# Group norms from running sums, and one matmul for the time step, in a four-layer mixing kernel

## The chip, the cores and the metric

One NeuronCore of a Trainium2 chip runs the whole program. The metric is device time in microseconds (us). The engines are TensorE (PE, with its weight loads as PEld), VectorE (DVE), ScalarE (ACT), GpSimd (POOL) and SyncE (SP), which issues most of the DMAs. They run side by side and wait for each other only by semaphores.

## The reference

Input `x` is 32 samples of 96 channels of 32 x 32 pixels. Four layers are applied, each as `x = x + layer(norm(x))`, with a group norm of its own over groups of three channels:

```
pooled = mean(x); routing = sigmoid(pooled @ rw.T + rb)     # layer 0: 3x3 convolution whose weights
y = conv3x3(x, (routing @ expert_weight))                   #   are mixed per sample from 8 experts
xs = [rows, columns, rows reversed, columns reversed]       # layer 1: selective scan in 4 directions
dts, B, C = split(x_proj @ xs, [6, 16, 16])                 #   rank 6, 16 states
delta = softplus(dt_proj @ dts + bias)
h = exp(delta * A) * h + (delta * x) * B                    #   over 1024 time steps
y = sum over states of h * C, plus x * D
y = gelu(batchnorm(conv1x1([x, max of shifted x - x])))     # layer 2: max over a cross of shifts
y = fractional Fourier mixing of 24 channels                # layer 3
group norm: (x - mean) / sqrt(var + 1e-5) over 3 channels x 1024 pixels
softplus(t) = max(t, 0) + log(1 + exp(-|t|))
```

## The kernel before

Layers 0 to 2 run in one loop over samples, `layers_0_to_2`; layer 3 (`layer_3`) runs after it on all samples and is the same in both versions.

The scan of one sample is cut into 48 units. A unit is one of 16 states for one of three blocks of 32 channels; its 128 partitions are four directions times 32 channels, its 1024 columns are time. For each unit GpSimd forms the input product (`inputs`, line 733), ScalarE the decay into PSUM (`decays`, line 690), VectorE runs the recurrence (`scan`, line 958), then the state is multiplied by C (`weigh`), on GpSimd for 22 of the odd units (line 741), on VectorE for the other 26 (line 964), and TensorE adds it to PSUM through an identity matrix (`sum_states`, line 476). `pool_weighs` says which units are GpSimd's. GpSimd runs three units ahead of the scan with its inputs, TensorE sums two units late; eight state buffers and two decay buffers go round.

Everything else of a sample is a filler between units. A body of the loop holds the scan of sample i, the work after the scan of sample i-1 (`post`) and the work ahead of the scan of sample i+1 (`pre`). Each unit has two slots, and the table `AT` says for each engine ahead of which slot a filler is issued. Engines issue in order, so a filler that waits holds up every unit behind it. `Steps` counts semaphores by name.

A group norm before the change: VectorE takes batch-norm statistics of two halves (`stats`, lines 814 and 816), TensorE averages mean and variance over the group (`group_mean`, a 96 x 96 matrix, one or two columns), VectorE forms the spread of the channel's mean (`spread`, lines 822 to 825), TensorE averages again (`group_variance`), VectorE adds epsilon (line 830), ScalarE takes logarithm and exponential (`root`, lines 525 and 527), VectorE runs a Newton step (`sharpen`, lines 836 to 842), and ScalarE applies scale and shift.

The time step before: layer 1's projections lie in `xb`, two planes of 1024 columns, for the row-wise and the column-wise directions. `low_rank` multiplies both planes by their weights, two matmuls for each half of each block, into the banks `mp` and `ma`; ScalarE takes the magnitude of each half, then exponential and logarithm over both (`softplus`), and VectorE adds the positive part, half by half (`sum_softplus`, line 847). GpSimd multiplies the scan's input by it (`times_delta`, line 746). SyncE reads `xb` back to DRAM (`bc`) and spreads the rows of B and C to all partitions (`spread`, line 270).

Other lines that matter: line 873 adds the convolution to the sample, line 904 adds the scan's result, line 923 adds Gelu's result, 951 takes maxima, 662 is Gelu with its table load, 596 and 599 copy the projections.

Of the kernel before, what the change touches and what calls it, by code (L numbers as in the profile page):

```python
# [13 lines left out]
L = HH * WW  # L14
# [38 lines left out]
GN_V = ["st0", "st1", "ag", "mg", "d", "q", "ve", "n1", "n2", "n3", "nb"]  # L53


def gn(n):
    return [f"{s}{n}" for s in GN_V]

# [3 lines left out]
SOFT = ("ab0", "ab1", "ee", "el")  # L62
PRE_V = (gn(1) + ["po", "r1", "rr", "cv0", "cv1"] + gn(2) + ["s1", "b1"] + ["dl00", "dl01", "dl10", "dl11"])
PRE_A = (["ln1", "ex1", "xp", "er", "wl", "w0", "w1", "ln2", "ex2", "xs0", "xs1", "xs2", "xf0", "xf1", "xs3",
          "xt0", "xt1", "xd"] + [f"{s}{j}" for j in range(2) for s in SOFT])
# [3 lines left out]
LATE_V = ["dl20", "dl21"]  # L69
# [3 lines left out]
POST_V = (["cb0", "cb1"] + gn(3) + [f"m{h}{n}" for h in range(2) for n in range(4)] + ["x30", "x31"] + gn(4))  # L73
POST_A = ["ln3", "ex3", "xw", "mz0", "mz1", "ge0", "ge1", "ln4", "ex4", "x4", "c0", "c1"]
# [4 lines left out]
AT = {'sync': {'in': 46, 'x3': 56, 'x1': 50, 'u0': 64, 'bc': 72, 'u1': 78, 'u2': 82}, 'pe': {'dt20': 0, 'dt21': 1, 'ga1': 6, 'gb1': 8, 'cb0': 10, 'cb1': 12, 'r': 14, 'ga3': 18, 'w0': 19, 'gb3': 22, 'w1': 23, 'cv0': 33, 'l0': 40, 'l1': 43, 'cv1': 48, 'ga4': 49, 'gb4': 50, 'ga2': 54, 'gb2': 55, 'c0': 54, 'c1': 56, 'xf0': 61, 'xf1': 64, 'xt0': 67, 'xt1': 68, 'dt00': 71, 'dt01': 73, 'dt10': 80, 'dt11': 84}, 'act': {'z20': 0, 'z21': 2, 'sp20': 3, 'sp21': 4, 'rt1': 8, 'xp': 11, 'er': 16, 'wl': 19, 'w0': 24, 'rt3': 28, 'xw': 33, 'mz0': 35, 'w1': 28, 'mz1': 37, 'ge': 45, 'rt4': 51, 'x4': 54, 'c0': 55, 'rt2': 58, 'c1': 58, 'xs0': 60, 'xs1': 61, 'xs2': 63, 'xf0': 64, 'xf1': 65, 'xs3': 66, 'xt0': 69, 'xt1': 70, 'xd': 73, 'z00': 77, 'z01': 78, 'sp00': 80, 'sp01': 81, 'z10': 82, 'z11': 87, 'sp10': 88, 'sp11': 90}, 'pool': {'du2': 18, 'du0': 82, 'du1': 95}, 'dve': {'st1': 4, 'dl20': 6, 'dl21': 6, 'sp1': 8, 've1': 9, 'nm1': 10, 'cb0': 13, 'cb1': 17, 'st3': 18, 'wl': 18, 'sp3': 19, 've3': 28, 'nm3': 31, 'm0': 35, 'm1': 39, 'cv0': 42, 'x3': 46, 'st4': 47, 'sp4': 49, 'cv1': 54, 've4': 51, 'st2': 55, 'nm4': 52, 'sp2': 56, 've2': 58, 'nm2': 60, 'dl00': 78, 'dl01': 79, 'dl10': 90, 'dl11': 92}}  # L79
# [19 lines left out]
def layers_0_to_2(nc, NB, a, x3d, x1d):  # L99
# [4 lines left out]
    with ExitStack() as ctx:  # L104
# [14 lines left out]
        dtw = sb("dtw", [128, NBLK, 2, 128])  # L119
# [3 lines left out]
        nrb, unit = cols[:, 0:1], cols[:, 1:2]  # L123
# [24 lines left out]
        sm = sb("sm", [C, 4, 28])  # L148
# [9 lines left out]

        decay = [ctx.enter_context(nc.psum_tensor(f"decay{j}", [128, L], F32)) for j in range(DECAY_RING)]
        ypsum = ctx.enter_context(nc.psum_tensor("ypsum", [128, L], F32))  # L160
        ma = ctx.enter_context(nc.psum_tensor("ma", [128, HALF], F32))
        mp = ctx.enter_context(nc.psum_tensor("mp", [128, HALF], F32))
# [4 lines left out]
        x_in, bc_out = sem("x_in"), sem("bc_out")  # L167
# [18 lines left out]
        SETUP_V = 13  # L186
# [49 lines left out]
        def _(sp):  # L236
# [56 lines left out]
            def post(b, p, s):  # L293
                if s == AT["sync"]["x3"]:
                    passed_step(pov, b, "x31")
# [56 lines left out]
        def _(pe):  # L352
# [16 lines left out]
            def group_mean(bank, steps, vsteps, b, n):  # L369
                wait_step(pe, vsteps, b, f"ag{n}")  # L370
                t = ma if bank == "a" else mp
                job(bank, steps, b, f"ga{n}", [(t[0:C, 0:2], gmean[:, :], sm[:, n - 1, 12:14])], [(vsteps, f"d{n}")])

            def group_variance(bank, steps, vsteps, b, n):
                wait_step(pe, vsteps, b, f"q{n}")
                t = ma if bank == "a" else mp
                job(bank, steps, b, f"gb{n}", [(t[0:C, 0:1], gmean[:, :], sm[:, n - 1, 16:17])], [(vsteps, f"ve{n}")])

            def low_rank(bank, steps, vsteps, b, j, h):
                t = ma if bank == "a" else mp  # L380
                job(bank, steps, b, f"dt{j}{h}", [(t[:, :], dtw[:, j, f, :], xb[:, f, HALF * h:HALF * (h + 1)])
                                                  for f in range(2)], [(vsteps, f"dl{j}{h}")])

            def pre(b, p, s):
                at = AT["pe"]
                if s == at["ga1"]:
                    group_mean("a", prep, prev, b, 1)
                if s == at["gb1"]:
                    group_variance("a", prep, prev, b, 1)
# [20 lines left out]
                if s == at["ga2"]:  # L410
                    group_mean("p", prep, prev, b, 2)
                if s == at["gb2"]:
                    group_variance("p", prep, prev, b, 2)
# [18 lines left out]
            def post(b, p, s):  # L432
# [8 lines left out]
                if s == at["ga3"]:  # L441
                    group_mean("a", pop, pov, b, 3)
                if s == at["gb3"]:
                    group_variance("a", pop, pov, b, 3)
# [1144 lines left out]
```

## Time and profile before

| | us |
|---|---|
| median of 3 runs | 6049.55 |
| runs | 6035.68 to 6049.97 |
| the profiled execution | 6041.98 |
| its span in the profile | 6040.1 |
| mean granted TensorE clock | 0.927 of full speed |

The profiled execution took 1.9 us more than its span. Busy shares are of the span; a group's mean is the time of one instruction, and instructions of one engine overlap at their ends, so that the distance of two starts is a little less than the mean. In a group's row the number after the second bar is the time that the engine was idle just before these instructions, and then who ended it.

### The profile page before, as it was taken

The numbers are of one execution on the slowest core, as the hardware profiler recorded it, in microseconds if no ns is written. First come the engines' busy times: TensorE is split into PE (matmuls) and PEld (weight loads), VectorE is DVE, ScalarE is ACT, GpSimd is POOL, SyncE is SP. The second block draws the span as 40 slices with busy tenths as digits, with TensorE's granted clock in tenths as the row PEclk, the third lists the DMA queues.
The fourth block names the chain that finished last, engine by engine and source line by source line (L and its number), as shares of the span: only waits on it lengthen the run. The fifth ranks groups of instructions, "written<-read, shape, count | busy, mean of one in ns | idle before, by whom it ended". The sixth has DMA issues, their size and how long they took to land. (4 is left out here: it accounts for less than half of the span.)

```text
span 6040.1 us, 56211 instructions
## 1 busy us (share of the span) xinstructions
PE 5216.1 (86%) x11680; PEld 2146.5 (36%) x11680; DVE 5352.6 (89%) x4799; ACT 3157.4 (52%) x3575; POOL 5419.5 (90%) x2346
## 2 busy tenths in 40 slices
PE   6889988898889988898898888988998888887558
PEld 2333333333333333333333333333333333332123
DVE  4899999999999999999999999999999999998363
ACT  3555555555555555555555555555555555554220
POOL 4999999999999999999999999999999999999000
PEclk8999999999999999999999999999999999998775
DMA  4454444444544444445434444455354444452107
GB/s 112 118 132 107 111 112 124 120 107 107 132 116 101 116 122 119 112 108 126 122 98 122 114 118 118 103 125 126 96 121 113 119 122 105 118 131 59 45 18 191
DMA packets 287196, 677.27 MB, mean 112 GB/s; under 512 B 126261, under 2 KB 126677, under 8 KB 284597
## 3 DMA queue, kind: packets, MB, share of 16 engines
q1 hardware_dynamic: 283316, 662.14, 44.7%
q10 hardware_dynamic: 3584, 12.58, 0.7%
q14 instruction: 281, 2.29, 0.1%
q8 instruction: 15, 0.25, 0.0%
HBM read 575.86 MB, written 48.23 MB: 103 GB/s over the span
## 5 line engine op out<-in xcount | busy, mean ns | idle before, releaser
L733 POOL TENSOR_TENSOR state<-du,bt 128x1024 f32<-128x1024 f32 x1536 | 3594.2, 2364 | 43.4 <-PE ypsum L476 42.3
L476 PE MATMUL ypsum<-state,ident 128*128 128x512 f32 x6144 | 2969.6, 622 | 270.0 <-POOL state L741 168.4
L690 ACT ACTIVATE decay<-delta,aneg 128x1024 f32<-128x1024 f32 x1536 | 1704.3, 1113 | 1388.1 <-DVE state L964 1027.5
L958 DVE TENSOR_TENSOR_SCAN decay<-decay,state 128x1024 f32<-128x1024 f32 x832 | 1901.0, 2285 | 73.9 <-ACT decay L690 50.3
L476 PEld LDWEIGHTS ypsum<-state,ident 128*128 128x128 f32 x6144 | 1193.6, 199 | 1804.0 <-issue 1435.3
L741 POOL TENSOR_TENSOR state<-state,ct 128x1024 f32<-128x1024 f32 x704 | 1662.8, 2362 | 51.9 <-DVE state L958 50.4
L958 DVE TENSOR_TENSOR_SCAN state<-decay,state 128x1024 f32<-128x1024 f32 x704 | 1604.4, 2279 | 24.8 <-ACT decay L690 24.0
L964 DVE TENSOR_TENSOR state<-decay,ct 128x1024 f32<-128x1024 f32 x832 | 1015.3, 1220 | 63.2 <-DMA ct<-bc_d 2.5
L364 PE MATMUL mp<-xpad,r 96*96 96x512 f32 x1152 | 533.5, 596 | 3.0 <-DVE x L923 1.4
L364 PE MATMUL ma<-yn,selj 128*96 128x512 f32 x768 | 340.2, 592 | 3.2 <-ACT yn L631 2.1
L471 PE MATMUL ypsum<-yn,ident 128*128 128x512 f32 x384 | 232.4, 737 | 104.5 <-ACT yn L631 103.0
L364 PE MATMUL mp<-r,dtw 128*128 128x512 f32 x384 | 236.3, 748 | 89.1 <-DVE delta L847 87.7
L364 PE MATMUL mp<-ew,r 128*96 128x432 f32 x768 | 301.1, 529 | 5.0 <-ACT r L569 4.3
L746 POOL TENSOR_TENSOR du<-du,delta 128x1024 f32<-128x1024 f32 x96 | 226.3, 2357 | 83.0 <-DVE delta L847 83.0
L364 PEld LDWEIGHTS mp<-xpad,r 96*96 96x96 f32 x1152 | 182.2, 163 | 277.7 <-issue 262.4
L364 PEld LDWEIGHTS ma<-yn,selj 128*96 128x96 f32 x768 | 125.0, 163 | 206.5 <-issue 196.0
L628 ACT ACTIVATE yn<-ypsum 128x1024 f32<-128x1024 f32 x96 | 98.2, 1023 | 178.8 <-PE ypsum L476 178.8
L364 PEld LDWEIGHTS mp<-ew,r 128*96 128x96 f32 x768 | 125.8, 164 | 173.3 <-issue 159.7
L364 PE MATMUL ma<-r,dtw 128*128 128x512 f32 x384 | 184.0, 602 | 0.0
L847 DVE SCALAR_TENSOR_TENSOR delta<-mp,delta 128x512 f32<-128x512 f32 x96 | 65.6, 683 | 129.8 <-ACT delta L551 129.8
L525 ACT ACTIVATE sm<-sm 96x1 f32<-96x1 f32 x128 | 26.0, 203 | 279.8 <-DVE sm L830 279.8
L364 PEld LDWEIGHTS mp<-r,dtw 128*128 128x128 f32 x384 | 88.0, 238 | 221.0 <-DVE delta L847 107.1
(177 smaller groups left out, 3595.7 us busy)
## 6 DMA issues: line engine op xcount, KB each, us to landing
bt<-bc_d SPq DMA_DIRECT2D x2048, 128.0 KB, 2.9
ct<-bc_d SPq DMA_DIRECT2D x2048, 128.0 KB, 4.4
du<-r SPq DMA_DIRECT2D x192, 128.0 KB, 2.4
bc_d<-r SPq DMA_DIRECT2D x64, 256.0 KB, 3.0
xin<-in_x SPq DMA_DIRECT2D x33, 384.0 KB, 3.9
du<-xrev SPq DMA_DIRECT2D x96, 128.0 KB, 2.4
du<-xwrap SPq DMA_DIRECT2D x96, 128.0 KB, 2.4
x3d<-x SPq DMA_DIRECT2D x32, 384.0 KB, 3.9
```

The source lines that it names most:

```text
L364: last = nc.tensor.matmul(out, lhs, rhs, start=(n == 0), stop=(n == len(parts) - 1))
L471: nc.tensor.matmul(ypsum[:, HALF * h:HALF * (h + 1)], ident[:, :], yn[:, j, HALF * h:HALF * (h + 1)], start=True, stop=False, skip_group_c ...
L476: last = nc.tensor.matmul(ypsum[:, HALF * h:HALF * (h + 1)], ident[:, :], state[u % STATE_RING][:, HALF * h:HALF * (h + 1)], start=(m == 0 ...
L525: nc.scalar.activation(v[:, 18:19], v[:, 17:18], ACT.Ln).then_inc(steps.sem, 1)
L628: nc.scalar.activation(yn[:, j, :], ypsum[:, :], ACT.Copy).then_inc(y_out, 1)
L690: nc.scalar.activation(decay[u % DECAY_RING][:, :], delta[:, j, :], ACT.Exp, scale=aneg[:, j, n:n + 1]).then_inc(exp_done, 1)
L733: nc.gpsimd.tensor_tensor(state[u % STATE_RING][:, :], du[:, j, :], bt[m][:, :], ALU.mult).then_inc(dbu_done, 1)
L741: nc.gpsimd.tensor_tensor(h, h, ct[m][:, :], ALU.mult).then_inc(pool_weighed, 1)
L746: nc.gpsimd.tensor_tensor(du[:, j, :], du[:, j, :], delta[:, j, :], ALU.mult).then_inc(steps.sem, 1)
L847: V.scalar_tensor_tensor(d, t[:, :], 0.0, d, ALU.max, ALU.add).then_inc(steps.sem, 1)
L958: V.tensor_tensor_scan(h if pool_weighs(u) else d, d, h, 0.0, ALU.mult, ALU.add).then_inc(scan_done, 1)
L964: V.tensor_tensor(state[u % STATE_RING][:, :], decay[u % DECAY_RING][:, :], ct[m][:, :], ALU.mult).then_inc(dve_weighed, 1)
```

## The change

- **Statistics.** `bn_stats` and `bn_aggr` go. The sum of a channel comes out of the pass that makes the image: VectorE's adds at lines 873, 904 and 923 become `scalar_tensor_tensor` with `accum_out`; for the first norm ScalarE copies the input with `accum_out`. TensorE averages the sums; ScalarE negates the mean from PSUM and squares the centred image with `accum_out`; TensorE averages the squares; ScalarE's logarithm reads PSUM and adds epsilon itself. VectorE keeps the Newton step alone.
- **The time step.** Two DMAs of six rows copy the second plane's rank rows beside those of the first, and one matmul with joined weights stands for two.
- **The banks.** `mp` and `ma` become halves of one tile `mm`; magnitude, the positive part and Gelu with its add run once over 1024 columns. Layer 2's first half now goes to `mp`, which the first convolution half has to leave, and waits for its own maxima alone.
- **Slots.** Some fillers move; GpSimd's products with the time step from slots 18, 82 and 95 to 22, 80 and 92, the magnitudes to one slot each, the first exponential from 80 to 79. ScalarE's squares get slots 4, 56, 20 and 49 for the norms 1 to 4, the copy with the sum slot 2.

```diff
+                if s == AT["sync"]["dt"]:
+                    passed_step(prea, b, "xt1")
+                    for n in range(2):
+                        at = 64 * n + 2 * STATES
+                        sp.dma_start(xb[at + RANK + 1:at + 2 * RANK + 1, 0, :], xb[at:at + RANK, 1, :]
+                                     ).then_inc(dt_in, 16)
...
-                job(bank, steps, b, f"dt{j}{h}", [(t[:, :], dtw[:, j, f, :], xb[:, f, HALF * h:HALF * (h + 1)])
-                                                  for f in range(2)], [(vsteps, f"dl{j}{h}")])
+                job(bank, steps, b, f"dt{j}{h}", [(t[:, :], dtw[:, j, :], xb[:, 0, HALF * h:HALF * (h + 1)])],
+                    [(vsteps, f"dl{j}")])
...
+                            wait(pe, dt_in, b * 32 + 32)
...
-                        wait_step(pe, pov, b, "m13")
-                        t = (ma, mp)[h]
+                        wait_step(pe, pov, b, f"m{h}3")
+                        t = (mp, ma)[h]
...
+            def squares(steps, psteps, b, n, bank, dst, src):
+                v = sm[:, n - 1, :]
+                wait_step(act, psteps, b, f"ga{n}")
+                nc.scalar.activation(v[:, NEGMEAN:NEGMEAN + 1], bank[0:C, 0:1], ACT.Copy, scale=-1.0).then_inc(steps.sem, 1)
+                wait_step(act, steps, b, f"mg{n}")
+                nc.scalar.activation(dst, src, ACT.Square, bias=v[:, NEGMEAN:NEGMEAN + 1],
+                                     accum_out=v[:, SQUARES:SQUARES + 1]).then_inc(steps.sem, 1)
...
-                nc.scalar.activation(delta[:, j, HALF * h:HALF * (h + 1)], (mp, ma)[h][:, :],
-                                     ACT.Abs).then_inc(steps.sem, 1)
+                nc.scalar.activation(delta[:, j, :], mm[:, :], ACT.Abs).then_inc(steps.sem, 1)
...
+            def add_and_sum(out, bank, add, n, h):
+                return V.scalar_tensor_tensor(out, bank, 1.0, add, ALU.mult, ALU.add,
+                                              accum_out=sm[:, n - 1, SUM0 + h:SUM0 + h + 1])
...
-                V.scalar_tensor_tensor(d, t[:, :], 0.0, d, ALU.max, ALU.add).then_inc(steps.sem, 1)
+                V.scalar_tensor_tensor(delta[:, j, :], mm[:, :], 0.0, delta[:, j, :], ALU.max, ALU.add).then_inc(steps.sem, 1)
...
-                        V.tensor_tensor(xr[p][:, half], xin[:, half], mp[0:C, :], ALU.add).then_inc(prev.sem, 1)
-                if s == at["st2"]:
-                    wait_step(dve, prev, b, "cv1")
-                    stats(prev, b, 2, xr[p])
-                if s == at["sp2"]:
-                    spread(prev, prep, b, 2, mp)
-                if s == at["ve2"]:
-                    variance(prev, prep, b, 2, mp)
+                        add_and_sum(xr[p][:, half], mp[0:C, :], xin[:, half], 2, h).then_inc(prev.sem, 1)
```

## Rows read from the trace of the kernel before

**Rows 1.** The page, part 1.

```profile
PE 5216.1 (86%) x11680; PEld 2146.5 (36%) x11680; DVE 5352.6 (89%) x4799; ACT 3157.4 (52%) x3575; POOL 5419.5 (90%) x2346
```

**Rows 2.** Windows, 1000 us: PE, PEld, DVE, ACT, POOL busy; clock; DMA.

```profile
1000.00:2000.00 1000.00, 892.46 (x2019) 368.58 (x2018) 935.62 (x833) 564.85 (x639) 982.03 (x426) 0.94 0.49 118
```

**Rows 3.** Groups by line: GpSimd's three groups of the loop.

```profile
L733 POOL TENSOR_TENSOR state<-du,bt 128x1024 f32<-128x1024 f32 x1536 | 3594.2, 2364 | 43.4 <-PE ypsum L476 42.3
...
L741 POOL TENSOR_TENSOR state<-state,ct 128x1024 f32<-128x1024 f32 x704 | 1662.8, 2362 | 51.9 <-DVE state L958 50.4 <-PE ypsum L476 1.4
...
L746 POOL TENSOR_TENSOR du<-du,delta 128x1024 f32<-128x1024 f32 x96 | 226.3, 2357 | 83.0 <-DVE delta L847 83.0
```

**Rows 4.** Timeline, GpSimd in one sample: start, us, instruction, idle before.

```profile
1900.38 2.34 POOL L741 TENSOR_TENSOR state<-state,ct 128x1024 f32<-128x1024 f32 x1 [1.33 <-DVE state L958]
...
1936.62 4.67 POOL L733 TENSOR_TENSOR state<-du,bt 128x1024 f32<-128x1024 f32 x2 [0.76 <-PE ypsum L476]
...
1944.09 4.67 POOL L733 TENSOR_TENSOR state<-du,bt 128x1024 f32<-128x1024 f32 x2
...
1948.71 2.37 POOL L741 TENSOR_TENSOR state<-state,ct 128x1024 f32<-128x1024 f32 x1
...
1953.32 2.37 POOL L746 TENSOR_TENSOR du<-du,delta 128x1024 f32<-128x1024 f32 x1
```

**Rows 5.** Timeline, start and end of GpSimd's work, TensorE in the tail.

```profile
75.58 2.34 POOL L746 TENSOR_TENSOR du<-du,delta 128x1024 f32<-128x1024 f32 x1 [75.13 <-DVE delta L847]
...
5581.08 2.34 POOL L741 TENSOR_TENSOR state<-state,ct 128x1024 f32<-128x1024 f32 x1 [3.36 <-DVE state L958]
...
5614.55 2.00 PE L364 MATMUL ma<-xwrap,l2w 96*96 96x512 f32 x2 [11.51 <-DVE xmax L951]
```

**Rows 6.** Windows over the span, VectorE in line 814, then 825.

```profile
0.00:6040.10 6040.10, 162.50 (x256) 0.93 0.46 112
...
0.00:6040.10 6040.10, 34.40 (x128) 0.93 0.46 112
```

**Rows 7.** Groups by line: the nearest passes to the new ones.

```profile
L847 DVE SCALAR_TENSOR_TENSOR delta<-mp,delta 128x512 f32<-128x512 f32 x96 | 65.6, 683 | 129.8 <-ACT delta L551 129.8
...
L1453 DVE SCALAR_TENSOR_TENSOR tmpa<-tmpb,tmpa 128x1024 f32<-128x1024 f32 x4 | 4.9, 1225 | 0.1
...
L1309 ACT ACTIVATE tmpa<-fr 128x1024 f32<-128x1024 f32 x4 | 4.2, 1052 | 13.0 <-DVE ph L1420 13.0
```

**Rows 8.** Timeline, VectorE from Gelu's add to the scan of unit 25.

```profile
1891.62 0.68 DVE L923 TENSOR_TENSOR x<-x,mp 96x512 f32<-96x512 f32 x1 [0.68 <-ACT mp L662]
1892.33 1.28 DVE L814 BATCH_NORM_STATS2 sm<-x 96x6 f32<-96x512 f32 x2
1893.71 0.21 DVE L816 BATCH_NORM_AGGREGATE sm<-sm 96x2 f32<-96x12 f32 x1
...
1897.59 0.14 DVE L822 COPY sm<-ma 96x1 f32<-96x1 f32 x1
...
1898.02 2.27 DVE L958 TENSOR_TENSOR_SCAN state<-decay,state 128x1024 f32<-128x1024 f32 x1
```

**Rows 9.** Timeline, TensorE: first and later matmul of the time step.

```profile
1938.09 1.88 PE L364 MATMUL mp<-r,dtw 128*128 128x512 f32 x4
...
1951.42 3.67 PE L364 MATMUL mp<-r,dtw 128*128 128x512 f32 x4 [2.86 <-DVE delta L847]
```

**Rows 10.** Windows: the stretch of the later of these matmuls.

```profile
1951.50:1955.00 3.50, 3.50 (x5) 1.49 (x6) 3.40 (x3) 0.00 (x0) 3.50 (x2) 0.52 0.13 35
```

**Rows 11.** Timeline: last projection rows, their store, the positive part.

```profile
1935.35 0.59 ACT L599 ACTIVATE r<-ma 64x512 f32<-64x512 f32 x1
...
1936.04 0.79 SPq L285 DMA_DIRECT2D bc_d<-r  x2
...
1951.28 0.68 DVE L847 SCALAR_TENSOR_TENSOR delta<-ma,delta 128x512 f32<-128x512 f32 x1
```

**Rows 12.** The page, part 6: a small transfer, us to landing.

```profile
du<-r SPq DMA_DIRECT2D x192, 128.0 KB, 2.4
```

More of the change, by code:

```diff
@@ L50, in wait_step, with gn_v, gn_a @@
     wait(eng, steps.sem, steps.value(b, name))
[L53 to L65, printed above, removed]
+def gn_v(n):
+    return [f"{s}{n}" for s in ("n1", "n2", "n3", "nb")]
+def gn_a(n):
+    return [f"{s}{n}" for s in ("mg", "sq", "ln", "ex")]
+SOFT = ("ab", "ee", "el")
+PRE_V = gn_v(1) + ["pa", "po", "r1", "rr", "cv0", "cv1"] + gn_v(2) + ["s1", "b1", "dl0", "dl1"]
+PRE_A = (["su1"] + gn_a(1) + ["xp", "er", "wl", "w0", "w1"] + gn_a(2) + ["xs0", "xs1", "xs2", "xf0", "xf1", "xs3",
+         "xt0", "xt1", "xd"] + [f"{s}{j}" for j in range(2) for s in SOFT])
 PRE_G = ["du0", "du1"]
@@ L122, in layers_0_to_2 @@
         cols = sb("cols", [128, 16])
[L123 removed]
+        nrb, unit, eps = cols[:, 0:1], cols[:, 1:2], cols[0:C, 2:3]
         dsum, bn_scale, bn_bias = cols[0:C, 4:5], cols[0:C, 5:6], cols[0:C, 6:7]
@@ L613, in late @@
             def late(b, p, s):
-                for h in range(2):
-                    if s == AT["act"][f"z2{h}"]:
-                        magnitude(latea, latep, b, 2, h)
+                if s == AT["act"]["z2"]:
+                    magnitude(latea, latep, b, 2)
                 for part in range(2):
@@ L637, in post @@
                     evacuate(b, 5)
+                if s == at["sq3"]:
+                    if not (isinstance(b, int) and b == NB - 1):
+                        wait_u(act, b + 2)
+                    squares(poa, pop, b, 3, ma, xwrap[:, :, :].rearrange("p h w -> p (h w)")[:, 0:L], x2[:, :])
                 if s == at["rt3"]:
-                    root(poa, pov, b, 3)
+                    root(poa, pop, b, 3, ma)
                 if s == at["xw"]:
                     wait_step(act, pov, b, "nb3")
-                    if not (isinstance(b, int) and b == NB - 1):
-                        wait_u(act, b + 2)
                     x = hw(x2[:, :])
@@ L658, in post @@
                 if s == at["ge"]:
-                    for h in range(2):
-                        t = (ma, mp)[h]
-                        wait_step(act, pop, b, f"l{h}")
-                        nc.scalar.activation(t[0:C, :], t[0:C, :], ACT.Gelu, scale=bn_scale,
-                                             bias=bn_bias).then_inc(poa.sem, 1)
+                    wait_step(act, pop, b, "l1")
+                    nc.scalar.activation(mm[0:C, :], mm[0:C, :], ACT.Gelu, scale=bn_scale,
+                                         bias=bn_bias).then_inc(poa.sem, 1)
                     nc.scalar.preload_act_table_set(EXP_LN_SET)
+                if s == at["sq4"]:
+                    squares(poa, pop, b, 4, ma, xmax[:, :], x2[:, :])
                 if s == at["rt4"]:
-                    root(poa, pov, b, 4)
+                    root(poa, pop, b, 4, ma)
                 if s == at["x4"]:
@@ L808, in _, with sharpen @@
             assert done[0] == SETUP_V
-            def stats(steps, b, n, img):
+            def add_and_sum(out, bank, add, n, h):
+                return V.scalar_tensor_tensor(out, bank, 1.0, add, ALU.mult, ALU.add,
+                                              accum_out=sm[:, n - 1, SUM0 + h:SUM0 + h + 1])
+            def sharpen(steps, asteps, b, n, bank):
                 v = sm[:, n - 1, :]
-                for h in range(2):
-                    V.bn_stats(v[:, 6 * h:6 * h + 6], img[:, HALF * h:HALF * (h + 1)]).then_inc(steps.sem, 1)
-                dve.drain()
-                V.bn_aggr(v[:, 12:14], v[:, 0:12]).then_inc(steps.sem, 1)
@@ L919, in post @@
                 if s == at["x3"]:
-                    for h in range(2):
-                        wait_step(dve, poa, b, "ge1" if h else "ge0")
-                        half = slice(HALF * h, HALF * (h + 1))
-                        V.tensor_tensor(x2[:, half], x2[:, half], (ma, mp)[h][0:C, :], ALU.add).then_inc(pov.sem, 1)
-                if s == at["st4"]:
-                    wait_step(dve, pov, b, "x31")
-                    stats(pov, b, 4, x2)
-                if s == at["sp4"]:
-                    spread(pov, pop, b, 4, ma)
-                if s == at["ve4"]:
-                    variance(pov, pop, b, 4, ma)
+                    wait_step(dve, poa, b, "ge")
+                    add_and_sum(x2[:, :], mm[0:C, :], x2[:, :], 4, 0).then_inc(pov.sem, 1)
                 if s == at["nm4"]:
-                    sharpen(pov, poa, b, 4)
+                    sharpen(pov, poa, b, 4, ma)
                 if s == SLOTS - 1 and not (isinstance(b, int) and b == NB - 1):
```

200 lines of the change are left out of this document (95 added, 105 removed).

## The prediction

> **What bounds the kernel now.** I read the page's first part, then the windows, then the groups of instructions by line, and last the timelines of one sample in the middle of the run. The page leaves three engines almost level: GpSimd 90%, VectorE 89%, TensorE 86% [rows 1]. That average also covers the last 450 us, in which the third layer runs and GpSimd does almost nothing. Inside the loop over samples the picture is plain: in 1000 us from the middle GpSimd is busy for 982.0, VectorE for 935.6, TensorE for 892.5 and ScalarE for 564.9 [rows 2]. GpSimd sets the pace.
>
> Its work there is 1536 + 704 + 96 = 2336 instructions of one kind [rows 3]. A pair of them starts at 1944.09 and the next at 1948.71, so one costs 2.31 us [rows 4], and all of them 5396 us. The first starts at 75.58 and the last ends at 5583.42 [rows 5]: 5507.8 us, so about 112 us are not GpSimd's work. The groups say who takes them: 43.4 us ahead of the input products, nearly all until TensorE has summed a state, 51.9 us ahead of the weighings, nearly all until VectorE has scanned, and 83.0 us ahead of the products with the time step, of which 75.1 is the start of the program [rows 3, 5]. One sample shows the pattern: a wait of 1.33 us for VectorE and one of 0.76 us for TensorE, both in its second half [rows 4].
>
> So the ceiling of the change is small and known. It leaves GpSimd's 2336 instructions as they are: 22 units of 48 are weighed there in both versions, since the function that says so is not in the diff. What can be won in the loop is 43.4 + 51.9 less the 3.4 us at the last weighing, which belong to the drain [rows 5]: 91.9 us, or 2.9 a sample.
>
> **What the change takes from VectorE.** Four norms a sample lose their statistics: 162.5 us over the run in two passes each, 34.4 for one small step [rows 6], and of the 128 norms each one more step of 0.21 that joins the passes and three of about 0.14 [rows 8], 27 and 54. That is 278 us, or 8.7 a sample. The sums come out of passes that stay (the two adds after the convolution, the two after the scan, the one after Gelu). Joined softplus sums: six passes of 0.683 us become three of 1.225 [rows 7], 0.4 us a sample less, and the pooled mean's extra step of some 0.26 gives that back. What a running sum adds to a pass no row shows: I take nothing, since the passes that take over cost by their elements alone (683 ns for 512, 1225 for 1024) [rows 7], and hold the other end, the pass twice as long, for a rival. So VectorE loses about 8.7 of its 161 us a sample (935.6 of 1000 us [rows 2], times a period of 5507.8 / 32 = 172.1).
>
> Where it loses them matters more. The late weighing at 1900.38 waits for a scan that starts at 1898.02 [rows 4, 8]. Ahead of this scan stand, since the add after Gelu at 1891.62, 0.68 us of waiting for Gelu, statistics of 1.4 and 0.2, and small steps from 1897.59 on, 0.4 [rows 8]: about 2.7 us in all, against a wait of 1.33. The second add after the convolution sheds another 1.5 us for the next late weighing. The statistics of the third norm, two passes earlier in the sample, give some 2 us more. Against this, one Gelu over both halves has to wait for the second half, where the first could start early; but the first matmul of that layer now waits for half as many maxima, so TensorE stands there less. I therefore count the waits for VectorE as gone.
>
> **What it adds to ScalarE.** Each sample gets four squares, one copy with a sum, and four negations of one column: 5 passes of about 1.05 us [rows 7] and little more, so some 6 us. ScalarE is idle for 435 us of 1000 [rows 2]: its mean does not matter, its order does. Behind a square that waits for TensorE's tiny matmul stands the next decay, and for that VectorE's scan waits. Three squares stand where ScalarE now waits for VectorE's small steps; there the wait is exchanged, not added. The square itself needs no table load: the third layer runs the same function with 1052 ns and none ahead of it [rows 7].
>
> **What it does to TensorE.** The time step needs one matmul, not two, for each of six half blocks. Four records of it take 1.88 us at the full clock [rows 9], so 6 x 0.9 = 5.6 us a sample, 3%, fall away. In exchange it waits for a transfer: the last rows leave ScalarE at 1935.94, the store of the same rows is issued at 1936.04, and the time step's first matmul starts at 1938.09 [rows 9, 11]. Two small transfers take about 0.8 us to issue, as the two of this store do [rows 11], and 2.4 us to land, as the nearest ones in the list of transfers do [rows 12]: 1939.2, so 1.1 us late, of which the halved matmul gives 0.9 back at once. Behind it on SyncE's queue stand the store, the loads of the next sample's state rows and the reloads of the scan's input; they move by 0.8 us. The code issues those loads seven units ahead of the product that reads them, so I cost that at nothing; without that lead it would be 0.8 us a sample.
>
> One rule speaks against this. After TensorE had stood for 2.86 us ahead of a later one of these matmuls, its four records took 3.67 us instead of 1.88 [rows 9], and the granted clock of that stretch was 0.52, close to the lower level of 1.2 GHz [rows 10]. The Trainium skill (TensorE: Matmul & The Clock Gate, HAM oscillation — how this bites in real kernels) says that a loop in which TensorE waits for a transfer on each turn can restart at the low clock on each turn. The trace agrees on the fall. By it, a new wait here would cost its length and nearly two matmul times again.
>
> **The chain to the new place of the product with the time step.** GpSimd's first such product moves up by one unit, to just behind the weighing at 1948.71, so to about 1951.0; before it stood at 1953.32, and its operand was ready at 1951.96 [rows 4, 11]. GpSimd would come 2.9 us earlier still with its waits gone, at 1948.1. So the operand has to be 3.9 us earlier than it was. It gains 2.7 + 1.5 us from the shorter chain above, about 1.05, the length of such a pass [rows 7], from ScalarE's exponential, which moves from behind a decay to ahead of it, and loses the 0.2 that the transfer leaves. That fits by about 1 us. It is the tightest place that I find, and why I leave a fifth of the waits standing: 91.9 x 0.8 = 73.5 us won.
>
> **Start and end.** At the start the halved matmuls run at the low clock and give more than the transfer takes: 0 to 2 us, I take 1. In the tail nothing overlaps: TensorE stands for 11.5 us until the last maxima are there [rows 5], and half of that layer can now run before, up to 3.5 us; the norms there trade about 2.9 us of statistics and small steps for two ScalarE passes of about 1.5, some 0.5 us each. I take 2.5.
>
> **Sum.** 73.5 + 1 + 2.5 = 77 us from the profiled execution's 6041.98: 5965. The median of the runs, 6049.55, is 7.6 above that execution; half of this is added: 5969.
>
> **The rivals.**
> *Only VectorE's part goes.* If the transfer holds TensorE, with the low clock behind it, the 43.4 us ahead of the input products stay: 6041.98 - 48.5 - 3.5 = 5990, and up to 6010 if the wait grows by half. For it: TensorE's latest point lies just before this. Against it: 5.6 us less work.
> *A pass with a running sum takes twice as long.* The Trainium skill (Vector Engine (DVE) Microarchitecture Reference, 7. Points that are easy to get wrong) says that such an instruction with two operands in SBUF that are not bf16 runs at half its rate, as no port is left for the sum. No run here shows one with a sum; these read one operand from PSUM. As a mechanism of this kernel: two adds after the convolution, two after the scan, one after Gelu, 4 x 0.68 + 1.2 = 3.9 us a sample come back, 1.9 of them ahead of the late weighing, where 2.7 went. Half of the waits for VectorE stay: about 5985.
> *The product with the time step comes too early.* If the operand is d us late at its new place, GpSimd stands for d in every sample: 31 d. At d = 2.5 us the whole gain is gone; at 3.9, a chain that is no faster than before, 121 us go and the time is 6086. This is the case on the other side. For it: a margin of 1 us. Against it: every piece of the chain that I can price gets shorter.
> *All waits go.* 6041.98 - 91.9 - 5 = 5945, or 5949 by the median.
>
> **How the numbers follow.** No change and a change tell apart at about 0.3%, 18 us: 6031 and 6068 are the bounds. Likeliest, most of the waits go, 5949 to 5985: 0.62. Only VectorE's part, 5985 to 6015: 0.14. Sums at half rate: 0.05. The product too early: 0.14, of which 0.06 end within 0.3% and 0.06 slower. Something that I don't see on ScalarE's order: 0.05, of which 0.02 slower and 0.02 the same. Faster 0.84, same 0.08, slower 0.08. The range reaches from the ceiling, 5944, to 6025, where the mixed cases end.
>
> **What would show it.** Right: GpSimd's busy share in the middle near 99.5%, with its idle time ahead of both kinds at under 20 us; VectorE near 890 us of 1000; half as many matmuls for the time step. Wrong: idle time ahead of the product with the time step in every sample, idle time ahead of input products that still ends with TensorE, or GpSimd's 2.31 us changed: I assume that pace, as all the rest hangs on it.

## The result and the profile after

The changed kernel takes 6005.5 us (median of 4 runs, 6003.54 to 6009.34), the kernel before beside it 6043.65 (6035.68 to 6049.97). The ratio is 0.9939, 95% interval 0.9926 to 0.9952: 38 us faster, where the prediction had about 77. The profiled execution took 6003.72 us, its span is 6001.9.

First the page, part 1, and the window from 1000 to 2000 us (busy time of PE, PEld, DVE, ACT, POOL; granted clock; DMA share; GB/s), beside [rows 1, 2].

```profile
PE 5129.4 (85%) x11424; PEld 2102.7 (35%) x11424; DVE 5127.9 (85%) x3968; ACT 3321.0 (55%) x3895; POOL 5420.8 (90%) x2346
```

```profile
1000.00:2000.00 1000.00, 880.45 (x1985) 362.00 (x1984) 899.99 (x684) 593.64 (x693) 987.92 (x428) 0.93 0.49 118
```

VectorE has lost 225 us of busy time and TensorE 87, ScalarE has gained 164. TensorE's mean granted clock fell from 0.927 to 0.911. GpSimd was to be busy for 99.5% of the middle and is for 98.8%. Its groups by line, beside [rows 3], say what it still waits for.

```profile
L765 POOL TENSOR_TENSOR state<-du,bt 128x1024 f32<-128x1024 f32 x1536 | 3593.4, 2365 | 28.9 <-PE ypsum L491 28.9
L773 POOL TENSOR_TENSOR state<-state,ct 128x1024 f32<-128x1024 f32 x704 | 1663.5, 2363 | 32.7 <-DVE state L947 32.6
L778 POOL TENSOR_TENSOR du<-du,delta 128x1024 f32<-128x1024 f32 x96 | 227.0, 2364 | 80.5 <-DVE delta L866 80.5
```

The three waits were 43.4 + 51.9 + 83.0 = 178.3 us [rows 3] and are 142.1. That fall of 36.2 is nearly the whole of the span's, 38.2. The wait for TensorE was to go for the most part and fell by a third, that for VectorE by 19 us. So the question is what stands in for the work that went.

The answer is in TensorE's groups for layer 2's matmuls (line 376 after). First the kernel before, then the changed one.

```profile
L364 PE MATMUL ma<-xwrap,l2w 96*96 96x512 f32 x64 | 43.8, 771 | 107.0 <-DVE xmax L951 101.8 <-issue 5.2
```

```profile
L376 PE MATMUL mm<-xmax,l2w 96*96 96x512 f32 x128 | 89.8, 792 | 0.0
L376 PE MATMUL mm<-xwrap,l2w 96*96 96x512 f32 x128 | 76.2, 677 | 108.5 <-DVE xr L845 100.7 <-issue 7.8
```

The prediction said that TensorE would stand there less, as it waits for half as many maxima. It stands just as long, 108.5 us for 107.0. Only the releaser is another: not the maxima but the add after the convolution (line 845, writing `xr`). Layer 2's first half now goes to the bank `mp`, and `mp` holds the first half of the convolution until VectorE has added it to the sample. That add has slot 40 on VectorE, while TensorE reaches the matmuls at its own slot 39. VectorE's timeline of one sample shows that the add comes just behind the last of the second half's maxima, so that TensorE in effect waits for all of them as before:

```profile
1869.96 0.69 DVE L940 TENSOR_TENSOR xmax<-mm,xwrap 96x512 f32<-96x512 f32 x1
1870.57 0.68 DVE L845 SCALAR_TENSOR_TENSOR xr<-mm,xin 96x512 f32<-96x512 f32 x1
```

TensorE in the same sample (start, us, instruction, idle before):

```profile
1871.31 1.22 PE L376 MATMUL mm<-xwrap,l2w 96*96 96x512 f32 x2 [3.36 <-DVE xr L845]
1872.32 1.91 PE L376 MATMUL mm<-xmax,l2w 96*96 96x512 f32 x2
1874.03 4.38 PE L491 MATMUL ypsum<-state,ident 128*128 128x512 f32 x8
1878.25 1.04 PE L376 MATMUL mm<-xwrap,l2w 96*96 96x512 f32 x2
1879.13 1.02 PE L376 MATMUL mm<-xmax,l2w 96*96 96x512 f32 x2
```

After the wait of 3.36 us the two matmuls on the maxima take 1.91 us; the second half's take 1.02 a little later. The granted clock of the stretch, in the windows (the clock is the third number from the end), is 0.72, and 1.00 again behind it:

```profile
1871.30:1877.30 6.00, 5.99 (x10) 2.46 (x11) 5.90 (x4) 3.52 (x3) 6.00 (x3) 0.72 1.04 231
1877.30:1883.00 5.70, 5.70 (x15) 2.36 (x14) 4.23 (x4) 2.78 (x3) 5.70 (x4) 1.00 0.97 216
```

None of this is new. The kernel before has the same stand, 3.16 us in its sample, and the lower clock behind it: TensorE's timeline, then the window. So the change lost next to nothing here; what it was to win here did not come.

```profile
1880.85 2.02 PE L364 MATMUL ma<-xwrap,l2w 96*96 96x512 f32 x2 [3.16 <-DVE xmax L951]
1882.66 1.91 PE L364 MATMUL ma<-xmax,l2w 96*96 96x512 f32 x2
```

```profile
1880.90:1885.00 4.10, 4.10 (x5) 1.58 (x6) 4.10 (x4) 2.04 (x2) 4.10 (x3) 0.50 1.04 231
```

In the changed kernel the second half's matmuls end only at 1880.15, and the joined Gelu needs both halves. So VectorE stands for Gelu, then for the decay that ScalarE holds behind Gelu, and GpSimd's weighing of unit 25, the late one of [rows 4], still waits.

```profile
1881.39 1.22 DVE L845 SCALAR_TENSOR_TENSOR x<-mm,x 96x1024 f32<-96x1024 f32 x1 [1.09 <-ACT mm L692]
1882.54 0.08 DVE L845 DVE_READ_ACCUMULATOR x<-mm,x 96x1 f32 x1
1883.82 2.30 DVE L947 TENSOR_TENSOR_SCAN decay<-decay,state 128x1024 f32<-128x1024 f32 x1 [1.20 <-ACT decay L722]
```

```profile
1889.73 2.34 POOL L773 TENSOR_TENSOR state<-state,ct 128x1024 f32<-128x1024 f32 x1 [0.43 <-DVE state L947]
```

Sorted by unit, the waits ahead of this one weighing come to 19.2 us over the run before and 17.5 after: the place where the prediction saw 2.7 us a sample shed has gained next to nothing. The inputs show two movements: those of unit 40 waited 32.6 us and now wait 9.7, but those of unit 33 waited 4.9 and now wait 14.5. With eight state buffers, the input of unit 33 has to wait until TensorE has summed unit 25.

### The profile page after: what moved, and what is told of

Its sections match the earlier page's. It is cut to its first block and busy times, and to the rows that moved or that the text cites. A ratio compares the mean times of both kernels' runs of the same rounds, so it can differ in the third digit from the quotient of the medians.

```text
span 6001.9 us, 54943 instructions
## 1 busy us (share of the span) xinstructions
PE 5129.4 (85%) x11424; PEld 2102.7 (35%) x11424; DVE 5127.9 (85%) x3968; ACT 3321.0 (55%) x3895; POOL 5420.8 (90%) x2346
## 5 line engine op out<-in xcount | busy, mean ns | idle before, releaser
L765 POOL TENSOR_TENSOR state<-du,bt 128x1024 f32<-128x1024 f32 x1536 | 3593.4, 2365 | 28.9 <-PE ypsum L491 28.9
L491 PE MATMUL ypsum<-state,ident 128*128 128x512 f32 x6144 | 3030.9, 635 | 207.7 <-POOL state L773 192.5
L773 POOL TENSOR_TENSOR state<-state,ct 128x1024 f32<-128x1024 f32 x704 | 1663.5, 2363 | 32.7 <-DVE state L947 32.6
L376 PE MATMUL mm<-xpad,r 96*96 96x512 f32 x1152 | 529.1, 595 | 1.6 <-DVE xr L845 0.9
L376 PE MATMUL mm<-yn,selj 128*96 128x512 f32 x768 | 340.2, 592 | 3.2 <-ACT yn L661 2.1
L376 PE MATMUL mm<-r,dtw 128*128 128x512 f32 x384 | 210.4, 632 | 126.4 <-DVE delta L866 92.6
L376 PE MATMUL mm<-ew,r 128*96 128x432 f32 x768 | 307.3, 531 | 3.5 <-ACT r L598 1.7
L778 POOL TENSOR_TENSOR du<-du,delta 128x1024 f32<-128x1024 f32 x96 | 227.0, 2364 | 80.5 <-DVE delta L866 80.5
L376 PEld LDWEIGHTS mm<-xpad,r 96*96 96x96 f32 x1152 | 183.1, 163 | 274.5 <-issue 272.1
L866 DVE SCALAR_TENSOR_TENSOR delta<-mm,delta 128x1024 f32<-128x1024 f32 x96 | 117.2, 1221 | 94.9 <-ACT delta L574 94.9
L376 PEld LDWEIGHTS mm<-yn,selj 128*96 128x96 f32 x768 | 125.0, 163 | 206.5 <-issue 189.2
L376 PEld LDWEIGHTS mm<-sm,gmean 96*96 96x96 f32 x640 | 91.1, 173 | 266.2 <-issue 224.8
L376 PEld LDWEIGHTS mm<-ew,r 128*96 128x96 f32 x768 | 122.2, 164 | 160.3 <-issue 142.5
L376 PE MATMUL mm<-xwrap,l2w 96*96 96x512 f32 x128 | 76.2, 677 | 108.5 <-DVE xr L845 100.7
L565 ACT ACTIVATE delta<-mm 128x1024 f32<-128x1024 f32 x96 | 98.3, 1024 | 125.1 <-PE mm L376 123.2
```

What stands on the lines that cost most here:

```text
L376: last = nc.tensor.matmul(out, lhs, rhs, start=(n == 0), stop=(n == len(parts) - 1))
L491: last = nc.tensor.matmul(ypsum[:, HALF * h:HALF * (h + 1)], ident[:, :], state[u % STATE_RING][:, HALF * h:HALF * (h + 1)], start=(m == 0 ...
L765: nc.gpsimd.tensor_tensor(state[u % STATE_RING][:, :], du[:, j, :], bt[m][:, :], ALU.mult).then_inc(dbu_done, 1)
L773: nc.gpsimd.tensor_tensor(h, h, ct[m][:, :], ALU.mult).then_inc(pool_weighed, 1)
L778: nc.gpsimd.tensor_tensor(du[:, j, :], du[:, j, :], delta[:, j, :], ALU.mult).then_inc(steps.sem, 1)
L866: V.scalar_tensor_tensor(delta[:, j, :], mm[:, :], 0.0, delta[:, j, :], ALU.max, ALU.add).then_inc(steps.sem, 1)
```

## The experiments

Theory A: the moved and joined banks tie layer 2 to the convolutions, and TensorE's stand there, with the low clock behind it, comes back as waits of GpSimd. Its rivals are called theory B, which in e1 and e2 is the joined Gelu and in e5 the order on ScalarE, and theory C, the length of ScalarE's squares. The table has the result of each run, with its ratio to the kernel before run beside it; the fourth column is the sum of GpSimd's waits in its three groups, the fifth the span less that sum. The edits are shown in short form. Waits by unit are the trace's idle times; the expectations have them up to 2 us larger each.

| kernel | median us | ratio to before, 95% interval | GpSimd's waits | span less waits |
|---|---|---|---|---|
| before | 6043.65 | | 178.3 | 5861.8 |
| changed | 6005.5 | 0.9939 [0.9926, 0.9952] | 142.1 | 5859.8 |
| e1 first add early | 6024.74 | 0.9971 [0.996, 0.9982] | 159.5 | 5862.2 |
| e2 two Gelus | 6033.46 | 0.9983 [0.9974, 0.9992] | 177.8 | 5858.8 |
| e3 short squares | 5991.61 | 0.9916 [0.9903, 0.993] | 134.3 | 5856.1 |
| e4 two matmuls | 6040.8 | 0.9994 [0.9984, 1.0004] | 174.0 | 5862.2 |
| e5 both adds early | 5972.41 | 0.9876 [0.986, 0.9892] | 113.4 | 5858.5 |
| e6 time step alone | 6029.98 | 0.9975 [0.9966, 0.9984] | 153.3 | 5867.1 |
| e7 20 units on GpSimd | 6112.13 | 1.0109 [1.0095, 1.0124] | 396.3 | 5715.7 |
| e8 Gelu's add early | 6036.69 | 0.9992 [0.9983, 1.0] | 176.1 | 5854.6 |
| e9 e5, two matmuls | 5998.67 | 0.9927 [0.9915, 0.994] | 137.0 | 5858.7 |
| e10 e5, no transfer | 5967.3 | 0.9877 [0.9863, 0.9891] | 109.0 | 5856.0 |
| e11 e5, statistics again | 6037.72 | 0.9991 [0.9982, 0.9999] | 176.0 | 5862.7 |

The last column is the point: where GpSimd's work is the same, all spans are 5854 to 5868 us and these waits. That is bookkeeping, as an engine's work and its waits make up the span by themselves; it does not show alone what bounds the kernel. But it says where an edit's gain has to appear: what it frees elsewhere counts as far as it shortens these waits.

### The banks (e1, e8, e5, e2)

```diff
-'cv0': 40, 'x3': 46    (VectorE's slots)
+'cv0': 38, 'x3': 46    (e1)
+'cv0': 40, 'x3': 45    (e8)
+'cv0': 38, 'x3': 45    (e5)
```

> Compared with the changed kernel (6005.5 us, 0.994 of the kernel before). The first add after the convolution moves from VectorE's slot 40 to 38, ahead of the second half of the maxima, and so the bank that layer 2's first matmul needs comes free earlier; nothing else differs. Theory A (that matmul waits for the bank, 100.7 us in all, TensorE then runs at half its clock and is late for everything up to the sum of unit 25; the waits of GpSimd at the weighing of unit 25, 19.3 us, and at the input product of unit 33, 15.8 us, come from there): TensorE's wait falls under 30 us, both waits of GpSimd nearly go, 5970 to 5980 us, ratio about 0.989. Theory B (the joined Gelu is late by itself) and theory C (ScalarE's squares hold up the decays): TensorE's wait falls too, but the time stays within 8 us of 6005.

e1 is 19 us slower than the changed kernel, outside all three forecasts. The wait ahead of layer 2 goes as theory A had it, but the next one comes up: the convolution's second half goes to `mp` too, which layer 2 holds until the joint add after Gelu, and that add comes at slot 46. TensorE's groups have 70.0 us there, where the changed kernel has none; then TensorE in the same stage:

```profile
L376 PE MATMUL mm<-xpad,r 96*96 96x512 f32 x1152 | 544.4, 609 | 71.5 <-DVE x L845 70.0 <-DVE xr L845 0.9 <-ACT r L603 0.7
```

```profile
1880.16 1.88 PE L491 MATMUL ypsum<-state,ident 128*128 128x512 f32 x4
1883.38 1.98 PE L491 MATMUL ypsum<-state,ident 128*128 128x512 f32 x4 [1.34 <-POOL state L773]
1887.57 1.90 PE L376 MATMUL mm<-xpad,r 96*96 96x512 f32 x2 [2.21 <-DVE x L845]
```

> The changed kernel with the joint add after Gelu alone issued earlier, slot 45 for 46; the first add after the convolution stays at slot 40. Theory A (the gain of moving both comes from freeing both banks): TensorE still stands some 100 us over the run ahead of layer 2's first matmul, until the first add after the convolution is done, GpSimd's wait ahead of the weighing of unit 25 stays near 19 us, and the time stays at 5990 to 6010 us. Rival: the earlier joint add is all that mattered, and the time is that of both moves, 5965 to 5980 us.

e8 is 31 us slower than the changed kernel, outside both forecasts. Theory A's stand is there, as the first line has it; the time that it gave is not. With the first bank still held, Gelu is as late as ever, and the add that now stands one slot earlier makes VectorE stand for it; behind it stands the scan that GpSimd's weighing needs. That weighing is now unit 23's: 68.1 us of waits stand ahead of it, and none ahead of unit 25's. VectorE, then GpSimd:

```profile
L376 PE MATMUL mm<-xwrap,l2w 96*96 96x512 f32 x128 | 81.5, 721 | 105.0 <-DVE xr L845 97.3 <-issue 7.8
```

```profile
1885.33 1.23 DVE L953 TENSOR_TENSOR state<-decay,ct 128x1024 f32<-128x1024 f32 x1
1889.84 1.22 DVE L845 SCALAR_TENSOR_TENSOR x<-mm,x 96x1024 f32<-96x1024 f32 x1 [3.28 <-ACT mm L692]
```

```profile
1893.35 2.35 POOL L773 TENSOR_TENSOR state<-state,ct 128x1024 f32<-128x1024 f32 x1 [1.48 <-DVE state L947]
```

> The changed kernel with two adds of VectorE issued earlier: the first add after the convolution from slot 40 to 38, so that layer 2's first matmuls find their bank free, and the joint add after Gelu from slot 46 to 45, so that the second half of the convolution finds its bank free. Theory A (the joined banks tie layer 2 to the convolutions; TensorE waits for a bank, falls to half its clock and is behind through the units 22 to 33, and ScalarE and the sums of the states with it): TensorE's waits for the two adds fall under 1 us a sample, GpSimd's waits ahead of the weighing of unit 25 and ahead of the inputs 33 and 40 fall from 46 us to under 20, and the time comes to 5965 to 5985 us. Theory B (the order on ScalarE is what costs, with its two waits in each norm for TensorE's tiny matmuls; the banks are a symptom): the waits for the banks go and the time stays at 6000 us or more, with VectorE's idle time for ScalarE's decays above 200 us.

Both moves together, each of which alone costs time, win 33 us, as theory A had it: 5972.41 us, faster than both kernels. TensorE goes through the stage without a stand at a granted clock of 1.00 (TensorE's timeline, then its window):

```profile
1857.23 1.05 PE L376 MATMUL mm<-xwrap,l2w 96*96 96x512 f32 x2
1858.11 1.02 PE L376 MATMUL mm<-xmax,l2w 96*96 96x512 f32 x2
1858.97 3.60 PE L491 MATMUL ypsum<-state,ident 128*128 128x512 f32 x8
```

```profile
1856.52:1862.52 6.00, 6.00 (x16) 2.48 (x15) 5.93 (x7) 0.02 (x1) 6.00 (x4) 1.00 1.06 238
```

The groups by line show the first bank free and the second nearly so (12.7 us), and GpSimd's waits ahead of inputs and weighings about half of the changed kernel's 28.9 and 32.7:

```profile
L376 PE MATMUL mm<-xpad,r 96*96 96x512 f32 x1152 | 531.8, 598 | 14.3 <-DVE x L845 12.7 <-DVE xr L845 0.9 <-ACT r L603 0.7
...
L376 PE MATMUL mm<-xwrap,l2w 96*96 96x512 f32 x128 | 68.7, 618 | 7.8 <-issue 7.8
```

```profile
L765 POOL TENSOR_TENSOR state<-du,bt 128x1024 f32<-128x1024 f32 x1536 | 3596.2, 2374 | 13.9 <-PE ypsum L491 13.9
L773 POOL TENSOR_TENSOR state<-state,ct 128x1024 f32<-128x1024 f32 x704 | 1671.1, 2374 | 18.4 <-DVE state L947 15.4
```

Sorted by unit, the waits at the weighing of unit 25 and ahead of the inputs of units 33 and 40 (17.5, 14.5 and 9.7 us in the changed kernel) are all gone; what is left stands mostly ahead of the input of unit 12 and the weighing of unit 21.

One sign of theory B is there too: VectorE's scans still stand 223 us for ScalarE's decays, for 256 in the changed kernel and 74 in the kernel before. But of all that only 15.4 us reach GpSimd as waits for a scan, so the sign was badly chosen.

```diff
-wait l1; Gelu(mm); add(x2, mm)
+for h in 0, 1: wait l{h}; Gelu(half h); add(x2, half h)
```

> The joined Gelu and its joined add are undone, alone: two Gelus of 512 columns, each behind its own half, two adds with a sum each, and the two sums are averaged by two matmuls. Theory A (the bank): the second half still comes late, only 0.4 us of Gelu and 0.5 us of the add can be won at the weighing of unit 25: 5992 to 6006 us, and TensorE's wait of 100 us ahead of layer 2's first matmul stays. Theory B (the joined Gelu): VectorE's wait for it and the wait at the weighing of unit 25 go, 5975 to 5985 us.

e2 takes the joining back and leaves the first half in `mp`: 28 us slower than the changed kernel, outside both forecasts, while the stand for the bank is there as theory A had it:

```profile
L376 PE MATMUL mm<-xwrap,l2w 96*96 96x512 f32 x128 | 80.1, 710 | 113.9 <-DVE xr L847 106.1 <-issue 7.8
```

So the missing gain does not lie in the joining. Why e2 is slower stays open. That the held bank is what costs rests on e5; a kernel with layer 2's first half back in `ma` and all else changed was not run.

### ScalarE's squares (e3)

```diff
-squares(..., xmax[:, :], x2[:, :])
+squares(..., xmax[:, 0:64], x2[:, 0:64])    (all four norms alike)
```

> The four squares of a sample run over 64 columns instead of 1024, which leaves 15 of 16 columns out of the variance; ScalarE is freed of about 4 us a sample, in the same places and order. Theory A (the bank): the decay behind the squares comes somewhat earlier, but the weighing of unit 25 hangs on Gelu: 5995 to 6005 us. Theory C (ScalarE's added passes hold up the decays and so GpSimd): most of the 57 us of waits in the loop go, 5955 to 5975 us.

The squares fall from 1.15 to 0.35 us each, 3.2 us a sample, and the time by 14 us, 0.4 a sample. That lies between the forecasts, nearer to theory A's. The length of ScalarE's squares costs something, but not most of the 39 us that are missing.

### The time step (e4, e6, e9, e10)

```diff
-[(t[:, :], dtw[:, j, :], xb[:, 0, half])]    (with the two transfers)
+[(t[:, :], dtw[:, j, f, :], xb[:, f, half]) for f in range(2)]
```

> The time step's part is undone, alone: two matmuls for each half block again, no transfer of rank rows and no wait for it. If the halved matmuls are what brought GpSimd's wait for the sum of unit 32 from 33.6 to 10.8 us, this wait comes back at 25 us or more and the time is 6015 to 6030 us. If the transfer takes back what the matmuls give, the time stays within 8 us of 6005; if the transfer costs more, it falls below 5997.

> The kernel before with nothing changed but the time step: the two transfers of the rank rows at slot 71 and one matmul with joined weights for two. Statistics, banks, Gelu and all slots stay as before. If the parts of the change add up, this part is worth here what taking it out of the changed kernel cost, 35 us, and the time is about 6008 us (ratio 0.994), the whole of the change's gain. Rival: it is worth so much only because the rest of the change has loaded TensorE and ScalarE's order, and alone it brings under 12 us: 6031 us or more.

> Both adds early (5972 us), and the time step's part of the change taken out again: no transfers, two matmuls for each half block. If TensorE's 5.6 us a sample are worth the same in every version, the 35 us that this cost in the changed kernel come again: 6005 to 6010 us. Theory A: they were worth so much because TensorE was behind after the bank waits; with the banks free they are worth what they were alone in the kernel before, 15 us: 5980 to 5992 us.

Taken out of the changed kernel, the part costs 35 us; alone in the kernel before it wins 15; taken out of e5 it costs 26. So e6 comes out close to its rival, and e9 lies between its two. What is left without the part, e4, can't be told from the kernel before (6042.73 beside it): while TensorE stands for a bank and has its old matmuls, the time that VectorE saved is worth nothing that shows. e4 is slower than any of its forecasts, and the wait that was to come back did not: 11.8 us ahead of the input of unit 40, for 9.7. Instead unit 25's weighing waits 26.3 us and unit 43's 15.0. The parts don't add up; the likely reason, not tested by itself, is that GpSimd waits for whichever engine is later.

```diff
-sp.dma_start(rank rows of plane 1 to plane 0)
-wait(pe, dt_in, b * 32 + 32)
```

> Both adds early (5972 us), and the two transfers of the rank rows left out with TensorE's wait for them; the second plane's share of the time step is thereby left out of the result. If the transfer costs what the prediction put on it, nothing that the matmul doesn't give back, the time stays within 8 us of 5972. Rival: TensorE's wait for it, 80 us over the run, is paid in part: 5960 us or less.

e10 leaves the second plane's share of the time step out. Its median is 5 us below e5's, but the runs of the two overlap, so no cost of the transfer shows. In the loop GpSimd's waits ahead of inputs and weighings are 31.7 us for 32.3; the first product with the time step comes 3.9 us earlier at the start (71.20 us of waiting for 75.07).

### VectorE's statistics and GpSimd's share (e11, e7)

```diff
+V.bn_stats(old[:, n - 1, 6 * h:6 * h + 6], img[:, half])    (h = 0, 1; n = 1 to 4)
```

> Both adds early (5972 us), and the statistics of two halves of all four norms given back to VectorE as a load whose result nothing reads, close to their old places (slots 4, 56, 18 and 47): 256 passes of about 0.65 us, 163 us over the run. If the late weighings wait for VectorE's scans as the prediction had it, GpSimd's waits for VectorE come back by at least 40 us: 6010 us or more. Rival: VectorE has room for them once TensorE's banks are free, and the time stays under 5985 us.

65 us slower than e5. The wait ahead of the weighings is 69.9 us for 18.4, and sorted by unit 36.3 of it stands ahead of unit 21 and 20.0 ahead of unit 37; unit 25, where the prediction had it, waits for nothing. With the banks free, the 161 us of statistics given back here cost 51.5 us in these waits, where the prediction priced all of VectorE's part at 48.5.

```profile
L766 POOL TENSOR_TENSOR state<-du,bt 128x1024 f32<-128x1024 f32 x1536 | 3584.6, 2357 | 24.7 <-PE ypsum L492 24.4
L774 POOL TENSOR_TENSOR state<-state,ct 128x1024 f32<-128x1024 f32 x704 | 1657.6, 2355 | 69.9 <-DVE state L964 65.9
```

```diff
-return u % 2 == 1 and u % 24 != 11
+return u % 2 == 1 and u % 24 not in (5, 11)
```

> The changed kernel with GpSimd weighing 20 units a sample, not 22: the units 5 and 29 go to VectorE as well. GpSimd has 64 x 2.31 = 148 us less to do, VectorE 64 x 1.2 = 77 us more. If GpSimd's own work still sets the pace of the changed kernel, most of the 148 us is won: 5860 to 5920 us. If VectorE, TensorE and ScalarE with their waits are so close behind that the freed time of VectorE is what the pace hangs on, GpSimd's waits grow by what its work shrinks and the time stays within 40 us of 6005; GpSimd's busy share in the middle then falls from 98.8% to about 96%.

Neither forecast: 107 us slower than the changed kernel. GpSimd's own part fell by 144 us, as its work did, but its waits rose by 254, half of it ahead of the weighings, half ahead of the inputs. By unit, 47.4 us stand ahead of the weighing of unit 7 and 57.8 ahead of 31, the next that GpSimd weighs behind the two that moved.

```profile
L765 POOL TENSOR_TENSOR state<-du,bt 128x1024 f32<-128x1024 f32 x1536 | 3588.0, 2360 | 153.5 <-PE ypsum L491 153.5
L773 POOL TENSOR_TENSOR state<-state,ct 128x1024 f32<-128x1024 f32 x640 | 1509.0, 2358 | 161.6 <-DVE state L947 161.6
```

So at these places VectorE, with one weighing more, comes later than GpSimd, and less work for GpSimd wins nothing: its work bounds the kernel only while the engines behind it keep up. Other units weren't tried.

## Why the prediction was wrong

Its sign was right and its bound was in the main, its size was twice too large.

**The bound.** GpSimd's work and waits account for every run above, and its pace stayed at 2.31 us. But e7 shows VectorE and TensorE closer behind than "GpSimd sets the pace" says.

**The step that failed** is "the first matmul of that layer now waits for half as many maxima, so TensorE stands there less", and with it "I therefore count the waits for VectorE as gone". The change's own description names a bank that the first convolution half has to leave; I priced the maxima and not the bank, nor the place of its reader on VectorE. TensorE stands 3.36 us there, and it is so in every sample but the last; over the run 108.5 us for 107.0, and without the tail 100.7 for 95.5. Idle time ahead of input products that ends with TensorE, which the prediction named as a sign of being wrong, is still 28.9 us, where it gave both kinds together under 20. Of the 91.9 us in the loop 33.7 were won, not 73.5: 14.5 ahead of the inputs, 19.2 ahead of the weighings. With both banks free, e5, 63 are won, 69% where I had put 80. Only in the tail, where no later sample's convolution holds the bank, did the step come true: there TensorE stood 11.51 us [rows 5] and stands 7.77, until the first half's last maximum is done (at 5575.40).

```profile
5575.49 1.99 PE L376 MATMUL mm<-xwrap,l2w 96*96 96x512 f32 x2 [7.77 <-issue]
```

How much of what is missing is the stand itself and how much the low clock behind it, no run tells apart; in the sample shown the matmuls and sums behind it take (1.22 - 1.05) + (1.91 - 1.02) + (4.38 - 3.60) = 1.8 us longer than in e5.

Two sections of the Trainium skill bear on this step. One (Perfetto Trace Analysis, Matmuls) asks for independent groups of matmuls to go round through different PSUM banks, so that emptying one overlaps the next; the trace agrees, as TensorE waits 3.36 us where layer 2 goes to a bank that the convolution's result still holds. e5 ends that wait with the same banks, by an earlier reader. The other (TensorE: Matmul & The Clock Gate, A second HAM failure mode: psum-queue depth-cycling) tells of a kernel whose clock goes up and down as TensorE is idle for short times between groups while it cycles through banks. Here the granted clock falls too and comes back (1.00, 0.72, 1.00), but the rows show it behind one stand of 3.36 us, not behind many short ones.

**VectorE's work.** 8.7 us a sample were to go. By the groups of instructions 275 us went, 8.6 a sample: the 278 of statistics and small steps as counted, 17 more by the joined passes, and some 20 came new, 13 of them 160 instructions of 79 ns that read the sums out. The page, where ends that overlap count once, has 225 us less. The price was put at 48.5 us in waits; e11 shows 51.5 for part of this work once the banks are free, and e4 nothing that shows while they aren't.

**The pass with a running sum** costs nothing extra, as I took it: 674 and 670 ns for 512 columns, where the adds without a sum took 681 and 657. The rival fell. The rule of the Trainium skill beside it (Vector Engine (DVE) Microarchitecture Reference, 7. Points that are easy to get wrong) speaks of two operands in SBUF; no run here shows such a pass, as these read one from PSUM.

**ScalarE.** Predicted were 6 us a sample. The squares, the copy and the negations have 201 us by the groups, 6.3 a sample; reading the sums out, which the prediction left out, adds 30 us. The joined magnitudes and Gelu give some 25 back, and the page has 164 us more, 5.1 a sample. "Exchanged, not added" held in size ahead of the logarithm: 280 us of waits became 153 + 91 ahead of logarithm and negation. VectorE's stands for ScalarE's decays, for which the sum has no term, rose from 74 to 256 us; e5, with 223, says that little of this reaches GpSimd.

**The time step.** Its matmuls fell from 420 to 210 us, 6.6 a sample for the 5.6 predicted. The transfer was to be 1.1 us late; TensorE waits 0.81 for it in this sample and 31 us over the run, the matmuls behind it take 1.12 for two, and e10 shows no cost of it in the loop. The fall of the clock that I weighed here stays where it was, at the bank and at the later matmuls behind the wait of 2.73 us. That the page has only 87 us less for TensorE is no contradiction: the sums of the states, in the same number, take 3030.9 us for 2969.6 at the lower mean clock (2986.3 in e5, where the clock is 0.929). TensorE's timeline, beside [rows 9]:

```profile
1927.82 1.12 PE L376 MATMUL mm<-r,dtw 128*128 128x512 f32 x2 [0.81 <-DMA r<-r]
1930.49 1.02 PE L376 MATMUL mm<-r,dtw 128*128 128x512 f32 x2
1939.39 1.12 PE L376 MATMUL mm<-r,dtw 128*128 128x512 f32 x2 [2.73 <-DVE delta L866]
```

**The product with the time step** came at its new place without a wait: VectorE's operand is ready at 1938.12 + 1.23 = 1939.35, GpSimd starts at 1939.57. The margin of 1 us is 0.2 in this sample. Over the run GpSimd waits for this operand only twice, both at the start, so the rival of the other side was near and didn't come.

**Start and end.** 2.5 us for 1 at the start (80.5 us of waiting for 83.0, of which 0.7 ahead of the first product) and 3.3 for 2.5 in the tail, from the last weighing to the end: 459.0 before [rows 5], 455.7 after. The range's lower end, 5944, should read 5945 by its own sum; nothing hangs on it.

The time lies in the range, and in the band of "only VectorE's part goes", but by luck: there the transfer was to hold TensorE and all waits for VectorE were to go, while 32.7 us of them stay.

## What to carry to other kernels

When a result moves to another buffer, look up who reads that buffer last and where this reader stands in the order of its engine; half as much to wait for is no gain if the place itself is taken. Look for the next such wait behind it before moving one: here each of two moves alone made the kernel slower, and both together made it faster. And write the time as one engine's work plus its waits, sorted by place: it shows whether a part's saving has reached the end. VectorE's savings were worth nothing that shows in e4, and part of them 65 us in e11.

## What the hardware showed

A pass with a running sum runs at its usual rate here and is followed by an instruction of its own that reads the sum out: 79 ns on VectorE, 186 ns on ScalarE. After a stand of 3.36 us TensorE's clock was at its lower level for a part of the next 6 us (0.72 on the mean). The first matmuls behind a stand don't always show it: behind 2.73 us in the changed kernel two took 1.12 us, close to the 1.02 of the full clock, but the eight sums behind them took 5.29, where eight take 3.60 at the full clock, and the granted clock there was 0.53. Behind 2.21 us in e1 the first two took 1.90.

```profile
1940.36 5.29 PE L491 MATMUL ypsum<-state,ident 128*128 128x512 f32 x8
```

```profile
1940.40:1941.40 1.00, 1.00 (x3) 0.48 (x2) 1.00 (x1) 0.00 (x0) 1.00 (x1) 0.53 0.00 0
```

Moving 148 us of work off the busiest engine to the next busiest made the kernel 107 us slower.
